# A scale search moved between engines: differences on VectorE and GpSimd, block sums on TensorE

## The edit

GpSimd rounds as before. The group is turned (transposed) once, so that a block's 64 values lie along partitions, and the difference is now taken by VectorE with one multiply-and-add from bytes and f32 in SBUF; for 3 of the 16 scales (numbers 3, 8 and 13) GpSimd takes it, as a multiply and an add. ScalarE squares in place in SBUF, one instruction of 1024 columns. TensorE sums the blocks: four f32 matmuls of 256 columns with a 0/1 matrix of 32 columns, which write four 32-row quarters of one bank; the 16 scales of a group accumulate in it. Per group there are eight f32 transposes that turn the units and two that turn the sums back, two copies of units and one of sums on ScalarE, and the choice is made from PSUM. The f16 parts, their DMAs and the reduction on VectorE are gone. The lags are now 1 slot (differences), 2 (squares) and 5 (sums).

```diff
-    ADD, SQUARE, SUM = 1, 2, 4
+    DIFFER, SQUARE, SUM = 1, 2, 5
     RING = 6
-    ERRORS = 5
+    ERRORS = 7
+    ROWS = 32
+    BANK_PAIR = (6, 7)
+    BY_POOL = (3, 8, 13)
...
+    def pool_slot(self, pool, i):
+        g, s = self.tile_and_shrink(i)
+        if i < self.STEPS:
+            wait(pool, self.unit_ready, 2 * (g + 1))
+            self.wait_differences(pool, i - self.RING)
+            self.nc.gpsimd.tensor_scalar(self.below[:, i % self.RING, :], self.unit[:, g % self.UNITS, :],
+                                         -1.0 / (FIRST + s), QMAX, ALU.mult, ALU.add).then_inc(self.rounds, 1)
+        n = i - self.DIFFER
+        if 0 <= n < self.STEPS and self.of_pool(n):
+            self.differ_pool(pool, n)
...
+    def differ_pool(self, pool, n):
...
+        pool.wait_ge(self.rounds, n + 1)
+        wait(pool, self.summed, n - self.ERRORS + 1)
+        nc.gpsimd.tensor_scalar(error, self.below[:, n % self.RING, :], float(FIRST + s), 0.0,
+                                ALU.mult, ALU.add).then_inc(self.multiplied, 1)
+        pool.wait_ge(self.multiplied, self.differences(n, True))
+        nc.gpsimd.tensor_tensor(error, error, self.unit[:, g % self.UNITS, :],
+                                ALU.add).then_inc(self.differed[1], 1)
+
+    def differ(self, dve, n):
+
+        g, s = self.tile_and_shrink(n)
+        dve.wait_ge(self.rounds, n + 1)
+        wait(dve, self.summed, n - self.ERRORS + 1)
+        self.nc.vector.scalar_tensor_tensor(self.error[:, n % self.ERRORS, :], self.below[:, n % self.RING, :],
+                                            float(FIRST + s), self.unit[:, g % self.UNITS, :],
+                                            ALU.mult, ALU.add).then_inc(self.differed[0], 1)
...
+        pe.wait_ge(self.squared, n + 1)
+        columns = self.error[:, n % self.ERRORS, :].rearrange("p (k q n) -> p q k n", k=2, q=4)
+        for q in range(4):
+            last = self.nc.tensor.matmul(
+                self.sum_place(g, slice(q * self.ROWS, (q + 1) * self.ROWS)),
+                self.pick[:, s, :], columns[:, q], start=(s == 0), stop=(s == SHRINKS - 1))
+        last.then_inc(self.summed, 1)
...
     def act_slot(self, act, i):
         g, at = i // SHRINKS, i % SHRINKS
         if at == 2 and 1 <= g < self.GROUPS - 1:
             self.take_absolute(act, g + 1)
-        if at == 6 and g + 1 < self.GROUPS:
-            self.take_high(act, g + 1)
-        if at == 7 and g + 1 < self.GROUPS:
-            self.stack_part(act, 0, g + 1)
-        if at == 10 and g + 1 < self.GROUPS:
-            self.stack_part(act, 1, g + 1)
+        if at == 6 and 1 <= g <= self.GROUPS:
+            self.copy_sums(act, g - 1)
+        if at == 8 and g + 1 < self.GROUPS:
+            self.copy_unit(act, g + 1, 0, self.bank(g + 1))
+        if at == 11 and g + 1 < self.GROUPS:
+            self.copy_unit(act, g + 1, 1, self.bank(g + 1))
         n = i - self.SQUARE
         if not 0 <= n < self.STEPS:
             return
-        wait(act, self.summed, n - self.ERRORS + 1)
-        for k in range(2):
-            act.wait_ge(self.differed, 2 * n + k + 1)
-            self.nc.scalar.activation(self.error[:, n % self.ERRORS, k * 512:(k + 1) * 512],
-                                      self.psum[:, self.bank_of[2 * n + k], :],
-                                      ACT.Square, bias=QMAX * (FIRST + n % SHRINKS)).then_inc(self.squared, 1)
+        self.wait_difference(act, n)
+        error = self.error[:, n % self.ERRORS, :]
+        self.nc.scalar.activation(error, error, ACT.Square,
+                                  bias=-QMAX * (FIRST + n % SHRINKS)).then_inc(self.squared, 1)
```

More of the change, by code:

```diff
@@ L12 @@
 I8 = mybir.dt.int8
-F8 = mybir.dt.float8e4
 AX = mybir.AxisListType
@@ L167 @@
 FIRST = 10
-SUBNORMAL = 512.0
-ROWS = 64
 class ScaleSearch:
@@ L184, with __init__ @@
     STEPS = GROUPS * SHRINKS
-    ADD, SQUARE, SUM = 1, 2, 4
+    DIFFER, SQUARE, SUM = 1, 2, 5
     SLOTS = STEPS + SUM
     RING = 6
-    ERRORS = 5
+    ERRORS = 7
     UNITS = 2
-    def __init__(self, nc, st, weights, scales, ident, psum, banks):
+    ROWS = 32
+    BANK_PAIR = (6, 7)
+    BY_POOL = (3, 8, 13)
+    def __init__(self, nc, st, weights, scales, ident, psum):
         import numpy as np
@@ L198, in __init__ @@
         self.psum = psum
-        self.users, self.bank_of = {}, {}
-        self.use(*banks)
         self.wt = st.sbuf("ss_w", [P, 2, GL])
@@ L204, in __init__ @@
         self.error = st.sbuf("ss_error", [P, self.ERRORS, GL])
-        self.errors = st.sbuf("ss_errors", [P, 2, GB, SHRINKS])
+        self.errors = st.sbuf("ss_errors", [P, GB, SHRINKS])
         self.base = st.sbuf("ss_base", [P, GROUPS * GB])
@@ L209, in __init__ @@
         self.shrink = st.sbuf("ss_shrink", [P, SHRINKS])
[L210 to L213, removed]
+        self.pick = st.sbuf("ss_pick", [P, SHRINKS, self.ROWS])
+        self.sums = st.sbuf("ss_sums", [P, GL // 4])
         self.consts = st.sem("ss_consts")
-        self.minus_ready = st.sem("ss_minus_ready")
         self.loaded = [st.sem(f"ss_loaded{k}") for k in range(2)]
@@ L218, in __init__ @@
         self.absolute = st.sem("ss_absolute")
+        self.scaled = st.sem("ss_scaled")
+        self.turned = st.sem("ss_turned")
         self.unit_ready = st.sem("ss_unit_ready")
-        self.high_ready = st.sem("ss_high_ready")
-        self.low_ready = st.sem("ss_low_ready")
-        self.stacked = st.sem("ss_stacked")
         self.rounds = st.sem("ss_rounds")
-        self.differed = st.sem("ss_differed")
+        self.differed = (st.sem("ss_differed_v"), st.sem("ss_differed_p"))
+        self.multiplied = st.sem("ss_multiplied")
         self.squared = st.sem("ss_squared")
         self.summed = st.sem("ss_summed")
+        self.sums_copied = st.sem("ss_sums_copied")
+        self.sums_turned = st.sem("ss_sums_turned")
+        self.chosen = st.sem("ss_chosen")
         self.raw_loaded = [st.sem(f"ss_raw_loaded{k}") for k in range(2)]
@@ L233, in __init__ @@
         self.loose = flat(self.below)[:, 0:4 * GL].bitcast(I8).rearrange("p (k n) -> p k n", k=2)
-        self.lift = flat(self.halves).bitcast(BF16)
         self.levels = flat(self.error)[:, 0:4 * GL].bitcast(I8).rearrange("p (g n) -> p g n", n=2 * GL)
+        self.lift = flat(self.error)[:, 4 * GL:5 * GL].bitcast(BF16)
         self.inverse = self.base
         self.LEVELS = GROUPS // 2
-    def use(self, *banks):
-        self.banks = banks
     def tile_and_shrink(self, n):
@@ L256, in rest, with of_pool, differences, wait_difference @@
         self.slots(slot, eng, self.SLOTS - self.next.get(slot.__name__, 0))
+    def of_pool(self, n):
+        return n % SHRINKS in self.BY_POOL
+    def differences(self, n, pool):
+        return sum(1 for m in range(n + 1) if self.of_pool(m) == pool)
+    def wait_difference(self, eng, n):
+        pool = self.of_pool(n)
+        wait(eng, self.differed[pool], self.differences(n, pool))
+    def wait_differences(self, eng, n):
+        for pool in (False, True):
+            wait(eng, self.differed[pool], self.differences(n, pool))
     def load(self, sp, g):
-        wait(sp, self.unit_ready, g - 1)
+        wait(sp, self.turned, 2 * (g - 1))
         sp.dma_start(self.wt[:, g % 2, :],
                      self.weights[:, g * self.GL:(g + 1) * self.GL]).then_inc(self.loaded[g % 2], 16)
-    def start_sp(self, sp):
-        self.load(sp, 0)
-        self.load(sp, 1)
     def sp_slot(self, sp, i):
@@ L270, in sp_slot @@
             self.load(sp, 2)
-        if at == 6 and g + 3 < self.GROUPS:
+        if at == 12 and g + 3 < self.GROUPS:
             self.load(sp, g + 3)
@@ L277, in start_pool @@
         nc = self.nc
+        flat = self.pick[:].rearrange("p s r -> p (s r)")
+        step = self.ROWS + 1
         for s in range(SHRINKS):
             nc.gpsimd.memset(self.shrink[:, s:s + 1], self.shrinks[s])
-            last = nc.gpsimd.tensor_scalar(self.add[:, s, :], self.ident[:], -SUBNORMAL * (FIRST + s), None, ALU.mult)
-        last.then_inc(self.consts, 1)
-    def pool_slot(self, pool, n):
-        g, s = self.tile_and_shrink(n)
[L285 to L289, removed]
@@ L291, in pe_slot @@
-    def pe_slot(self, pe, i):
-        nc, n = self.nc, i - self.ADD
+        nc.gpsimd.memset(flat, 0.0).then_inc(self.consts, 1)
+        pool.wait_ge(self.consts, 1)
+        nc.gpsimd.memset(flat[0:BLOCK, 0:step * (SHRINKS - 1) + 1:step], 1.0).then_inc(self.consts, 1)
+        pool.wait_ge(self.consts, 2)
+        nc.gpsimd.memset(flat[BLOCK:P, SHRINKS:SHRINKS + step * (SHRINKS - 1) + 1:step],
+                         1.0).then_inc(self.consts, 1)
+    def pool_slot(self, pool, i):
[8 more added lines that the diff above has]
+            self.differ_pool(pool, n)
@@ new lines, in differ_pool @@
+    def differ_pool(self, pool, n):
+        nc = self.nc
+        g, s = self.tile_and_shrink(n)
+        error = self.error[:, n % self.ERRORS, :]
[6 more added lines that the diff above has]
```

(90 more changed lines are left out.)

## The program it belongs to

```python
TURBO_BLOCK_SIZE = 64
QMAX = 15
SHRINKS = np.linspace(0.4, 1.0, 16)

def mse_quant_dequant(w):
    O, I = w.shape
    wb = w.reshape(O, I // TURBO_BLOCK_SIZE, TURBO_BLOCK_SIZE)
    amax = jnp.max(jnp.abs(wb), axis=-1, keepdims=True)
    base = jnp.maximum(amax, 1e-08) / QMAX
    best_err = jnp.full(amax.shape, jnp.inf, dtype=w.dtype)
    best_scale = base
    for s in SHRINKS:
        scale = base * jnp.asarray(s, dtype=w.dtype)
        deq = jnp.clip(jnp.round(wb / scale), -QMAX, QMAX) * scale
        err = jnp.sum((deq - wb) ** 2, axis=-1, keepdims=True)
        upd = err < best_err
        best_err = jnp.where(upd, err, best_err)
        best_scale = jnp.where(upd, scale, best_scale)
    deq = jnp.clip(jnp.round(wb / best_scale), -QMAX, QMAX) * best_scale
    return deq.reshape(O, I)
```

## Baseline

| | before |
|---|---|
| median of three executions | 1283.41 us (1280.76 to 1286.62) |
| span of the profiled execution, slowest core | 1278.6 us |
| spans of the eight cores in it | 1263.8 to 1278.6 us |
| TensorE busy | 902.0 us (71%) |
| TensorE weight loads busy | 444.7 us (35%) |
| VectorE busy | 916.4 us (72%) |
| ScalarE busy | 666.0 us (52%) |
| GpSimd busy | 399.6 us (31%) |
| mean granted TensorE clock, core 3 | 0.848 |

### Its profile

The page is one execution under the profiler, slowest core; times in us unless marked ns, Lnnn a source line. Parts: engine busy times, 40 slices in busy tenths (PEclk is TensorE's granted clock), DMA queues, the critical chain, the costliest instruction groups (busy, mean ns, idle before and its releaser), DMA issues. The chain is left out here.

```text
span 1278.6 us, 15688 instructions; the slowest of 8 cores (1263.8 to 1278.6 us)
## 1 busy us (share of the span) xinstructions
PE 902.0 (71%) x5224; PEld 444.7 (35%) x5224; DVE 916.4 (72%) x1512; ACT 666.0 (52%) x1252; POOL 399.6 (31%) x377
## 2 busy tenths in 40 slices
PE   1777779787345567775798757778775686867957
PEld 0233334333112122221353223344443463326624
DVE  4547783577588489998978668987877796755750
ACT  2567543464457256663668645563465432864521
POOL 3511120121355045441745252410000004962800
PEclk9678786889577788887899988999887897898969
DMA  8100000000443111111871010001130001433500
GB/s 220 46 6 1 26 9 1 26 9 26 139 135 121 27 40 34 34 34 34 270 241 33 1 58 17 2 1 66 53 144 22 1 1 60 155 92 111 157 9 17
DMA packets 27105, 79.14 MB, mean 62 GB/s; under 512 B 4593, under 2 KB 6258, under 8 KB 23058
## 3 DMA queue, kind: packets, MB, share of 16 engines
q1 hardware_dynamic: 20610, 67.38, 16.5%
q10 hardware_dynamic: 6416, 10.76, 3.3%
HBM read 69.20 MB, written 0.52 MB: 55 GB/s over the span
## 5 line engine op out<-in xcount | busy, mean ns | idle before, releaser
L288 POOL TENSOR_SCALAR ss_below<-ss_unit 128x1024 uint8<-128x1024 f32 x256 | 285.3, 1115 | 506.3 <-PE psum L314 428.9
L311 PE MATMUL psum<-ss_stack,ss_minus 128*64 128x512 f16 x1024 | 241.3, 432 | 147.6 <-ACT ss_error L358 115.9
L394 DVE TENSOR_REDUCE ss_errors<-ss_error 128x16 f32<-128x1024 f32 x256 | 299.0, 1211 | 41.4 <-ACT ss_error L358 36.9
L358 ACT ACTIVATE ss_error<-psum 128x512 f32<-128x512 f32 x512 | 272.7, 612 | 69.3 <-PE psum L314 41.1
L314 PE MATMUL psum<-ss_below,ss_add 128*64 128x512 fp8e4 x1024 | 238.6, 425 | 0.0
L311 PEld LDWEIGHTS psum<-ss_stack,ss_minus 128*64 128x64 f16 x1024 | 70.8, 117 | 311.1 <-issue 244.5
L314 PEld LDWEIGHTS psum<-ss_below,ss_add 128*64 128x64 bf16 x1024 | 74.6, 120 | 29.6 <-issue 17.7
L2218 POOL CAST gq_ident<-ident 128x128 f16<-128x128 f32 x1 | 0.3, 289 | 228.2 <-POOLq L64 228.2
L769 PE MATMUL psum<-gat_probs_t,gat_feat 128*64 128x512 f32 (+1 forms) x128 | 53.8, 572 | 13.0 <-ACT gat_sum_t L853 13.0
L925 DVE COPY gat_probs_t<-psum 128x512 f32<-128x512 f32 (+1 forms) x32 | 17.7, 552 | 52.3 <-PE psum L757 52.3
L1769 DVE MAX8 th_top<-th_work 128x8 f32<-128x512 f32 x80 | 54.8, 685 | 0.1
(11 more groups left out here) (441 smaller groups left out, 1858.6 us busy)
## 6 DMA issues: line engine op xcount, KB each, us to landing
ss_w<-in_w_quantised SPq DMA_DIRECT2D x16, 512.0 KB, 4.2
ss_stack<-ss_halves ACTq DMA_DIRECT2D x64, 128.0 KB, 2.8
bf_whole<-in_d_w SPq DMA_DIRECT2D x4, 1024.0 KB, 7.5
le_store<-in_d_w SPq DMA_DIRECT2D x4, 1024.0 KB
lw_wq<-in_Wq SPq DMA_DIRECT2D x4, 1024.0 KB, 8.4
out_weights<-in_Wo SPq DMA_DIRECT2D x4, 1024.0 KB, 6.2
ss_w<-in_w_quantised SPq DMA_DIRECT2D x4, 1024.0 KB, 4.9
ss_unit<-in_w_quantised SPq DMA_DIRECT2D x4, 1024.0 KB, 5.9
```

The lines of the kernel that those rows point to most:

```text
L288: self.nc.gpsimd.tensor_scalar(self.below[:, n % self.RING, :], self.unit[:, g % self.UNITS, :], -1.0 / (FIRST + s), QMAX, ALU.mult, ALU.a ...
L311: nc.tensor.matmul(acc[half(row), :], self.minus[:], self.stack[:, g % self.UNITS, row, at], start=True, stop=False)
L358: self.nc.scalar.activation(self.error[:, n % self.ERRORS, k * 512:(k + 1) * 512], self.psum[:, self.bank_of[2 * n + k], :], ACT.Square, b ...
L394: nc.vector.tensor_reduce(self.errors[:, g % 2, :, s], self.blocks(self.error[:, n % self.ERRORS, :]), AX.X, ALU.add).then_inc(self.summed, 1)
```

## On the chip

New time over old: 1.0729, so slower.

The changed kernel took 1378.35 us (median of four, 1371.15 to 1400.0) against 1285.01 us: a ratio of 1.0729, with a 95% interval from 1.0678 to 1.078. Executions in which one die ran at a lower clock, as that of 1400.0 us, are left out of this ratio and of every time and difference given from here on, and the changed kernel then stands at 1378.05 us. It is slower by about 93 us. The profiled executions span 1376.9 and 1278.6 us on their slowest cores.

A forecast was written before the change was run, and what follows sets the result against it. No one engine was taken to bound the search's stretch; VectorE was nearest in the broadcast feed-forward, elsewhere engines wait on each other. Terms -25 - 22 + 20 + 2 = -25 us gave 1258 us, range 1222 to 1298 us.

The forecast's parts named there:

- VectorE's multiply-add: Scale search on VectorE: 208 two-operand multiply-adds, priced between 1211 and 1349 ns each, about 266 us.
- 53 us freed on VectorE: Reductions (299.0 us) and low parts (20.2 us) removed, about 266 us added; perhaps half on the path: -25 us.
- GpSimd's 48 pairs of a multiply and an add: GpSimd in the search: about 170 us over its 285.3 us fits into 820 us; slowest where slots are dense, perhaps +2 us.
- TensorE's block sums at 1.5 us a step: TensorE in the search: f32 quarters overlap, some 1.5 us a step; with transposes and copies in attention's way, +20 us.
- TensorE no longer waiting for ScalarE to empty PSUM banks: TensorE's first matmuls of a step: of 115.9 us of waits perhaps a fifth held up other work, -22 us.
- The way to the other side: Strongest slower case: no quarter overlap, TensorE 2.4 us a step, transposes where attention needs it, pairs holding up VectorE: 1300 us.

## Looking back

### Why the prediction was wrong

It forecast 1258 us and the kernel took 1378.35 us (1285.01 us before).

**VectorE's multiply-add: the step that failed.** The changed kernel takes the differences of the scale search on VectorE, one multiply-add of 128 x 1024 values from bytes and f32 in SBUF for 13 of 16 scales. The prediction priced it between the old reduction's 1211 ns and the 1349 ns of the old subtraction that made the low f16 part, about 266 us for 208, and counted on 53 us freed on VectorE, half of it (-25 us) on the path. It measured 1745 ns, 355.3 us in all, so with 299.0 us of reductions and 20.2 us of low parts gone VectorE had 36 us more to do instead of 53 us less. The cause is not the operation: with GpSimd's instructions cut to 16 columns the same multiply-add took 1220 ns. It is that it reads two operands from SBUF while GpSimd works. With a reduction that reads one SBUF operand in its place, all else kept, VectorE's pass took 1210 ns, GpSimd's rounding fell from 1594 to 1138 ns, and the kernel from 1378.05 to 1275.03 us. Those 103 us are the main cause of the measured outcome; they are more than the whole loss of 93 us. The waits are mutual, and the prediction had no term for them on either engine: VectorE lost 208 x (1745 - 1210) ns = 111 us, and the roundings 256 x (1594 - 1062) ns = 136 us against the 1062 ns that they took when GpSimd's multiply-and-add pairs were left out as well. The lost time stands in the search's slots, the fixed places in each engine's program behind which its other work of the feed-forward and latent weights queues, and these two stages lost 90 us.

The Trainium skill, in "SBUF — State Buffer", section "Who interferes with whom", states that a VectorE instruction with two SBUF inputs contends with a GpSimd instruction that reads SBUF, that the second to issue fully blocks, and that `tensor_reduce` never contends. The traces agree: the longest multiply-add lasted 2187 ns more than the shortest, near the length of a GpSimd add (2337 ns), and one that started during such an add ended 1.09 us after it, while reductions stayed at 1209 ns. An instruction of 256 columns with one input in PSUM and one in SBUF never took over 426 ns, while its neighbour of the same size with both in SBUF took up to 1697 ns. What the change did, in these terms, was to put 208 instructions that contend in the place of 256 that don't.

**The sign was in the trace of before.** These are the shortest, median and longest durations (ns) there of GpSimd's rounding and of VectorE's product that scales a group, with two SBUF operands of 1024 columns:

```profile
L288 POOL TENSOR_SCALAR ss_below<-ss_unit x256: 1044/1045/2962, 37.8 to 840.9; 128x1024 uint8<-128x1024 f32 x128
L372 DVE TENSOR_TENSOR ss_unit<-ss_w,ss_runit x16: 1224/1227/1971, 12.9 to 774.6; 128x1024 f32<-128x1024 f32 x16
```

The product averaged 1469 ns over the search. The prediction used 1349 ns as an upper bound, but that mean came from 15 instructions among 256 reductions, which stayed between 1198 and 1223 ns. A mean under rare contention is not a bound for the case in which every step contends.

**GpSimd's 48 pairs of a multiply and an add, +2 us.** The prediction let them fit into the 820 us of the search. That went wrong twice. A pair was priced at 3.5 us; beside VectorE's one-operand pass that holds (1137 + 2372 ns), but here it took 1482 + 2712 ns = 4.2 us. And it does not fit where slots are dense: without the pairs the kernel took 1323.8 us, 54.3 us less, and in the kernel with the one-operand pass leaving the pairs out gave another 42.5 us. A stage's own density counts, not the share of 820 us: in the latent weights GpSimd was busy 127.15 of 144 us.

**TensorE's block sums at 1.5 us a step, +20 us.** The prediction expected the four f32 matmuls into four 32-row quarters to overlap, and by the busy time they do; the price of a step was too high. It measured 0.77 us a step, less than the 1.9 us before. Doing the sums twice, 1.21 us a step, added 17.9 us, at a granted clock that rose with it. What the sums, the transposes and the copies together cost on the path was not separated, so the +20 us stay untested.

**TensorE no longer waiting for ScalarE to empty PSUM banks, -22 us.** This term wasn't separated. With the one-operand pass and without the pairs, the redesign took 1232.56 us, 0.9611 of before (1283.26 us in that comparison), so some 50 us less, although VectorE's 297.5 us of passes there are only 22 us less than the 299.0 us of reductions and 20.2 us of low parts before. So the redesign without the contention does gain, and by more than VectorE's relief alone; but that kernel leaves out part of the computation, and which of its changes gives how much is open.

**The way to the other side.** The prediction's way to a slower kernel, at 1300 us, was f32 quarters that don't overlap and pairs that hold up VectorE. The first didn't happen. The second did: without the pairs the multiply-add fell from 1745 to 1588 ns. But the plain roundings hold VectorE up too, and VectorE holds up GpSimd, which it didn't name, and it was 78 us too low.

**The clock.** TensorE's mean granted clock fell from 0.848 to 0.759 on the slowest cores. It is not the main cause: the one-operand kernel ran at 0.789 and was no slower than before, and with doubled sums the clock rose to 0.813 (in the latent weights from 0.69 to 0.81) and the kernel was slower. How much of the loss the lower clock adds, and what lowered it, was not separated.

### What to carry to other kernels

Before moving elementwise work between VectorE and GpSimd, look at each VectorE instruction's SBUF operands and not only at its length: one that reads two of them stands in the way of GpSimd and is stood in the way of, by up to about the length of the other's instruction (here 1.2 us became 1.7 us on average, 3.4 us at worst), while a reduction runs beside GpSimd at full speed. One operand is no free pass for every instruction: VectorE's 128x512 scaling of the latent probabilities (`tensor_scalar`, one tile and one value a row) took at most 523 ns beside GpSimd instructions of 16 columns and up to 2557 ns beside full ones. Take a new instruction's upper price from the longest duration of its kind in the trace, not from the mean, and read a wide gap between shortest and longest as a warning, even where there are few of them. And a helper engine's share of the whole span hides the stage in which its slots are densest: GpSimd's was 52% here, and 127.15 of 144 us in the latent weights.

### What the runs showed that was not expected

Even tiny VectorE instructions stand still for much of a GpSimd instruction: the 128x16 subtraction in the feed-forward's chain, which reads two SBUF operands, took 2049 ns on average, at most 232 ns before. Without the pairs it took 1060 ns, and with the one-operand pass and no pairs 338 ns. GpSimd is held up too when it is the small one: a rounding of 16 columns averaged 526 ns beside full multiply-adds, with a shortest of 202 ns.

Four f32 matmuls of 256 columns into four 32-row quarters, eight records in the trace, kept TensorE busy only 0.77 us a step, though 32 f32 matmuls of the same width into 64 rows had cost 0.59 us each in the graph attention before.
